# The last group of a graph kernel takes bias times sd on VectorE, with the last stages in a new order

### Which function is being tuned?

```python
# x is (16, 512, 128), adj is (512, 512)
def L0(x):                                  # eight linear steps
    h = x @ fc_in_w.T + fc_in_b
    for _ in range(8):
        h = h + dt * (alph * 0.5 * (adj @ h - h) + h @ w_eff - h + x)
    return h
def L1(x):                                  # x scaled by row sums of adj and of a softmax
    parts = [x, s*x, s*s*x, s*x, s*s*x, a*x, a*a*x]
    return concat(parts, axis=2) @ W + b
x = layernorm(x + L0(x))
x = layernorm(x + L1(x))
```

### Which lines change?

In the last group VectorE multiplies the bias by sd and adds the product of W in two instructions, as in the other groups. The diagonals, the matmuls with them and the copy are gone, with their buffers and semaphores. The order of the stages from the end of group 2 on is another (before, `sd1` of POOL was an entry of the same list).

```diff
@@ -110,9 +110,6 @@
         fcw_in = sb("fcw_in", [P, D])
         b_in = sb("b_in", [P, 1])
         RF = sb("RF", [P, I3, J3, D])
-        spent = RF[:, :, :, :].rearrange("p i j d -> p (i j) d")
-        sd_diag = spent[:, 0:4, :].rearrange("p (u b) d -> p u b d", u=2)
-        plain = spent[:, 4:8, :].rearrange("p (u b) d -> p u b d", u=2)
         binom = sb("binom", [P, STEPS + 1])
         Qc = sb("Qc", [P, I3, 2, NV])
         Qrow = sb("Qrow", [3 * KS, D])
@@ -188,7 +185,6 @@
             sem, ("wide_made", "mixed", "tail_taken", "adapt_sum", "res_full"))
         sq2_done, ss2_step, rt2_done, nr2_step, out_ready = map(
             sem, ("sq2_done", "ss2_step", "rt2_done", "nr2_step", "out_ready"))
-        diag_made, plain_taken = map(sem, ("diag_made", "plain_taken"))
         stored = [sem(f"stored{i}") for i in range(NT)]
 
         L = G - 1
@@ -231,26 +227,27 @@
...
-                 ("splitxT", 15), ("R", 14, 1), ("O2", 3, 3), ("ss1", 3, 2), ("R", 14, 2), ("T", 3, 1), ("nr2", 2, 2),
-                 ("nr2", 2, 3), ("R", 14, 3), ("W", 3, 0, 0), ("R", 15, 0), ("sq2", 3, 0), ("R", 15, 1),
-                 ("W", 3, 1, 0), ("T", 3, 2), ("sq1", 3, 3), ("ss1", 3, 3), ("sd1", 3, 2), ("R", 15, 2), ("R", 15, 3),
-                 ("ss2", 3, 0), ("sd1", 3, 3), ("sq2", 3, 1), ("W", 3, 2, 0), ("T", 3, 3), ("O1", 4, 0),
-                 ("ss2", 3, 1), ("sq2", 3, 2), ("O1", 4, 1), ("nr2", 3, 0), ("nr2", 3, 1), ("O1", 4, 2),
-                 ("ss2", 3, 2), ("O1", 4, 3), ("nr2", 3, 2), ("W", 3, 3, 0), ("O2", 4, 0), ("sq1", 4, 0),
-                 ("ss1", 4, 0), ("O2", 4, 1), ("T", 4, 0), ("sq1", 4, 1), ("sq2", 3, 3), ("sd1", 4, 0), ("ss1", 4, 1),
-                 ("O2", 4, 2), ("T", 4, 1), ("ss2", 3, 3), ("sq1", 4, 2), ("sd1", 4, 1), ("W", 4, 0, 0), ("T", 4, 2),
-                 ("O2", 4, 3), ("ss1", 4, 2), ("sq1", 4, 3), ("sq2", 4, 0), ("nr2", 3, 3), ("sd1", 4, 2),
-                 ("W", 4, 1, 0), ("T", 4, 3), ("ss1", 4, 3), ("ss2", 4, 0), ("sd1", 4, 3), ("W", 4, 2, 0),
-                 ("sq2", 4, 1), ("ss2", 4, 1), ("W", 4, 3, 0), ("sq2", 4, 2), ("ss2", 4, 2), ("sq2", 4, 3),
-                 ("nr2", 4, 0), ("ss2", 4, 3), ("nr2", 4, 1), ("nr2", 4, 2), ("nr2", 4, 3)]
...
+                 ("sq2", 2, 3), ("T", 3, 0), ("y1", 15), ("O2", 3, 3), ("splitxT", 15), ("ss1", 3, 1), ("nr2", 2, 2),
+                 ("sd1", 3, 0), ("ss2", 2, 3), ("R", 14, 1), ("sd1", 3, 1), ("T", 3, 1), ("R", 14, 2), ("sq1", 3, 2),
+                 ("ss1", 3, 2), ("sq1", 3, 3), ("y2", 15), ("T", 3, 2), ("W", 3, 0, 0), ("R", 14, 3), ("nr2", 2, 3),
+                 ("ss1", 3, 3), ("sd1", 3, 2), ("R", 15, 0), ("R", 15, 1), ("sd1", 3, 3), ("sq2", 3, 0),
+                 ("W", 3, 1, 0), ("R", 15, 2), ("ss2", 3, 0), ("T", 3, 3), ("R", 15, 3), ("sq2", 3, 1),
+                 ("W", 3, 2, 0), ("O1", 4, 0), ("ss2", 3, 1), ("O1", 4, 1), ("sq2", 3, 2), ("nr2", 3, 0),
+                 ("ss2", 3, 2), ("nr2", 3, 1), ("O1", 4, 2), ("O1", 4, 3), ("nr2", 3, 2), ("W", 3, 3, 0),
+                 ("O2", 4, 0), ("sq1", 4, 0), ("ss1", 4, 0), ("O2", 4, 1), ("sd1", 4, 0), ("T", 4, 0), ("sq1", 4, 1),
+                 ("ss1", 4, 1), ("sq2", 3, 3), ("O2", 4, 2), ("sd1", 4, 1), ("T", 4, 1), ("ss2", 3, 3), ("sq1", 4, 2),
+                 ("W", 4, 0, 0), ("T", 4, 2), ("ss1", 4, 2), ("O2", 4, 3), ("sq1", 4, 3), ("sq2", 4, 0),
+                 ("nr2", 3, 3), ("sd1", 4, 2), ("W", 4, 1, 0), ("T", 4, 3), ("ss1", 4, 3), ("ss2", 4, 0),
+                 ("sd1", 4, 3), ("W", 4, 2, 0), ("sq2", 4, 1), ("W", 4, 3, 0), ("ss2", 4, 1), ("sq2", 4, 2),
+                 ("nr2", 4, 0), ("ss2", 4, 2), ("sq2", 4, 3), ("nr2", 4, 1), ("ss2", 4, 3), ("nr2", 4, 2),
+                 ("nr2", 4, 3)]
@@ -513,9 +510,6 @@
                 act.wait_ge(wide_made, at + 1)
                 if at:
                     act.wait_ge(res_full, mix_before(g, u, at))
-                if g == L:
-                    nc.scalar.activation(plain[:, u % 2, :, :], MIX_BANKS[mix_set(g, u)][0][:, :, 0:D],
-                                         ACT.Copy).then_inc(plain_taken, 1)
                 tail_v, parts = MIX_BANKS[mix_set(g, u)][1], adapt[mix_set(g, u)]
                 for m, factor in enumerate((a1, a2)):
                     last = nc.scalar.activation(parts[:, m, :, :], tail_v[:, :, m * D:(m + 1) * D],
@@ -613,16 +607,6 @@
                     Z0[:, t, :, :], Z0[:, t, :, :],
                     g_bias[:, t, :].unsqueeze(1).to_broadcast([P, GB, D]), ALU.add).then_inc(base_full, 1)
 
-            def deviation1(g, u):
-                if g == L:
-                    pool.wait_ge(sd1_step, NORM1 * (NT * g + u + 1))
-                    if u >= 2:
-                        pool.wait_ge(wide_made, w_at[("W", g, u - 2, 0)] + 1)
-                    for b in range(SIZES[g]):
-                        last = nc.gpsimd.tensor_scalar(sd_diag[:, u % 2, b, :], ident[:, :], sd[0][:, u, b:b + 1], None,
-                                                       ALU.mult)
-                    last.then_inc(diag_made, 1)
-
             def mix(g, u, half):
                 at = w_at[("W", g, u, half)]
                 r = unit(res, g, u)[:, 2 * half:2 * half + 2, :]
@@ -635,7 +619,7 @@
                 nc.gpsimd.tensor_tensor(r, r, parts[:, 0, :, :], ALU.add).then_inc(res_full, 1)
 
             run({"Ah": a_split, "W": mix, "wpa": wp_add, "wp": wp_low, "splitx": split_x,
-                 "splitxT": split_xT, "O1": outer1, "base": base, "sd1": deviation1})
+                 "splitxT": split_xT, "O1": outer1, "base": base})
 
         @block.vector
         def _(dve):
@@ -921,20 +905,17 @@
                     dve.wait_ge(coef_done, 1)
                 if earlier(q) is not None and half == 0:
                     dve.wait_ge(out_ready, earlier(q) + 1)
-                if g < L and half == 0:
+                if half == 0:
                     dve.wait_ge(sd1_step, NORM1 * (q + 1))
                 dve.wait_ge(wide_made, at + 1)
-                if g < L:
-                    for t in range(2):
-                        b = 2 * half + t
-                        last = v.scalar_tensor_tensor(unit(res, g, u)[:, b, :], bias_c[:, :], sd[0][:, u, b:b + 1],
-                                                      pair[:, t, 0:D], ALU.mult, ALU.add)
-                    last.then_inc(mixed, 1)
-                    dve.wait_ge(mixed, MIX * at + 1)
-                else:
-                    dve.wait_ge(plain_taken, u + 1)
-                v.scalar_tensor_tensor(r, pair[:, :, D:2 * D], s1[:, u:u + 1], r if g < L else plain[:, u % 2, :, :],
-                                       ALU.mult, ALU.add).then_inc(mixed, 1 if g < L else 2)
+                for t in range(2):
+                    b = 2 * half + t
+                    last = v.scalar_tensor_tensor(unit(res, g, u)[:, b, :], bias_c[:, :], sd[0][:, u, b:b + 1],
+                                                  pair[:, t, 0:D], ALU.mult, ALU.add)
+                last.then_inc(mixed, 1)
+                dve.wait_ge(mixed, MIX * at + 1)
+                v.scalar_tensor_tensor(r, pair[:, :, D:2 * D], s1[:, u:u + 1], r,
+                                       ALU.mult, ALU.add).then_inc(mixed, 1)
                 dve.wait_ge(mixed, MIX * at + 2)
                 v.scalar_tensor_tensor(r, pair[:, :, 2 * D:3 * D], s2[:, u:u + 1], r,
                                        ALU.mult, ALU.add).then_inc(mixed, 1)
@@ -1184,12 +1165,8 @@
                 pair, tail_v = MIX_BANKS[mix_set(g, u)]
                 for t in range(2):
                     weights = [unit(a, g, u)[:, 2 * half + t, :] for a in hT]
-                    three(pe, pair[:, t, 0:PW], weights, [a[:, 0:PW] for a in WC], True, g < L)
+                    three(pe, pair[:, t, 0:PW], weights, [a[:, 0:PW] for a in WC], True, True)
                     last = three(pe, tail_v[:, t, :], weights, [a[:, PW:NP5 * D] for a in WC], True, True)
-                if g == L:
-                    pe.wait_ge(diag_made, u + 1)
-                    for t in range(2):
-                        last = pe.matmul(pair[:, t, 0:D], sd_diag[:, u % 2, t, :], bias_c[:, :], start=False, stop=True)
                 last.then_inc(wide_made, 1)
 
             run({"A2": power2, "A3": power3, "vec": vec, "vback": vec_back,
```

### What did one profiled run look like?

The page is one execution under the profiler, slowest core; times in us unless marked ns, Lnnn a source line. Parts: engine busy times, 40 slices in busy tenths (PEclk is TensorE's granted clock), DMA queues, the critical chain, the costliest instruction groups (busy, mean ns, idle before and its releaser), DMA issues.

```text
span 406.8 us, 6072 instructions
## 1 busy us (share of the span) xinstructions
PE 391.2 (96%) x2099; PEld 344.1 (85%) x2099; DVE 236.9 (58%) x687; ACT 178.1 (44%) x497; POOL 150.2 (37%) x169
## 2 busy tenths in 40 slices
PE   7999999999999999999999999999999999999980
PEld 3678978799888989998888999988899999999980
DVE  7777444246326667553366754633576575758885
ACT  5625331233525345252433445342354634545564
POOL 2325210424750353423632235415421236423462
PEclk9999999999999999999999999999999999999996
DMA  7800210011010001110300202010000100010101
GB/s 247 268 2 1 77 53 0 18 61 53 0 52 2 1 2 30 50 52 0 105 0 2 77 1 79 27 53 0 2 26 0 34 21 27 0 53 2 41 15 52
DMA packets 16374, 16.11 MB, mean 40 GB/s; under 512 B 1564, under 2 KB 11036, under 8 KB 16344
## 3 DMA queue, kind: packets, MB, share of 16 engines
q1 hardware_dynamic: 16056, 15.20, 12.0%
q10 hardware_dynamic: 288, 0.52, 0.3%
HBM read 11.53 MB, written 4.19 MB: 39 GB/s over the span
## 4 chain that ended last, share of the span: by engine, by line
PE 88%; DVE 6%; ACT 2%; issue 1%; DMA 1%; POOLq 0%; SPq 0%; POOL 0%; ACTq 0%; DVEq 0%
PE left L288 14%; PE left L290 14%; PE left L289 14%; PE right_pair L288 9%; PE right_pair L290 8%; PE right_pair L289 8%; PE wide L288 4%; PE wide L290 4%; PE wide L289 4%; PE tail L290 2%; PE tail L289 2%; PE tail L288 2%; PE turn L1169 1%; DMA Z<-in_adjT 1%; ACT late L545 1%
## 5 line engine op out<-in xcount | busy, mean ns | idle before, releaser
L631 POOL TENSOR_TENSOR adapt<-adapt 128x256 f32<-128x256 f32 x32 | 23.6, 739 | 110.2 <-ACT adapt L521 110.0
L589 POOL TENSOR_TENSOR x_lo<-x_in,x_hi 128x512 fp32r<-128x512 f32 x15 | 19.5, 1301 | 55.7 <-ACT x_hi L458 55.6
L864 DVE TENSOR_TENSOR Z<-right_pair,g_bias 128x128 f32<-128x128 f32 x48 | 13.9, 290 | 32.2 <-ACT Z L481 31.7
L600 POOL TENSOR_TENSOR y0T_lo<-xt_in,y0T_hi 128x512 fp32r<-128x512 f32 x16 | 21.1, 1322 | 29.0 <-ACT y0T_hi L465 29.0
L480 ACT ACTIVATE Z_hi<-right_pair 128x128 fp32r<-128x128 f32 x64 | 17.5, 273 | 30.8 <-PE right_pair L290 30.6
L521 ACT ACTIVATE adapt<-tail,a 128x256 f32<-128x256 f32 x60 | 24.9, 467 | 12.1 <-PE tail L290 12.0
L288 PE MATMUL left<-U_hi,A3T_hi 128*128 128x512 f32 (+1 forms) x80 | 28.3, 354 | 0.0
L606 POOL TENSOR_TENSOR U_lo<-Z,U_hi 128x512 fp32r<-128x512 f32 (+1 forms) x20 | 21.4, 1076 | 18.4 <-ACT U_hi L488 18.4
L288 PE MATMUL left<-Z_hi,A3T_hi 128*128 128x512 f32 (+1 forms) x80 | 28.0, 350 | 0.0
L290 PE MATMUL left<-U_hi,A3T_lo 128*128 128x512 f32 (+1 forms) x80 | 28.0, 350 | 0.0
L290 PE MATMUL left<-Z_hi,A3T_lo 128*128 128x512 f32 (+1 forms) x80 | 28.0, 350 | 0.0
(11 more groups left out here) (261 smaller groups left out, 1197.3 us busy)
## 6 DMA issues: line engine op xcount, KB each, us to landing
xt_in<-in_xT SPq DMA_DIRECT2D x16, 256.0 KB, 3.0
x_in<-in_x SPq DMA_DIRECT2D x15, 256.0 KB, 3.0
out<-late SPq DMA_DIRECT2D x12, 256.0 KB, 2.4
late<-in_adjP SPq DMA_DIRECT2D x4, 256.0 KB, 5.7
out<-late SPq DMA_DIRECT2D x8, 128.0 KB, 1.8
Z<-in_adjT SPq DMA_DIRECT2D x3, 256.0 KB, 4.9
x_in<-in_x ACTq DMA_DIRECT2D x1, 256.0 KB, 2.9
Z<-in_adjT ACTq DMA_DIRECT2D x1, 256.0 KB, 4.8
```

Of the source, the lines that this page charges most:

```text
L589: nc.gpsimd.tensor_tensor(xs[1][:, n % 2, :, :].rearrange("p t d -> p (t d)"), x_in[:, n % GB, :], f32(xs[0][:, n % 2, :, :].rearrange("p ...
L600: nc.gpsimd.tensor_tensor(yT[0][1][:, n % 2, :], xt_in[:, n % GB, :], f32(yT[0][0][:, n % 2, :]), ALU.subtract).then_inc(xts_low, 1)
L631: nc.gpsimd.tensor_tensor(parts[:, 0, :, :], parts[:, 0, :, :], parts[:, 1, :, :], ALU.add).then_inc(adapt_sum, 1)
```

### What were the times without the change?

| | |
|---|---|
| median of three runs | 408.79 us (408.61 to 408.86) |
| profiled execution | 408.72 us, span 406.8 us |
| PE busy | 391.2 us, 96% |
| DVE busy | 236.9 us, 58% |
| ACT busy | 178.1 us, 44% |
| POOL busy | 150.2 us, 37% |
| PE in the last three of 40 slices | 9, 8, 0 tenths |
| DVE in the last three of 40 slices | 8, 8, 5 tenths |

### Faster or slower?

The edit hardly moved the run time (-0.42%).

The changed kernel takes 406.89 us (median of 6 runs, 406.57 to 407.39) against 408.7 us of the kernel before, timed beside it: a ratio of 0.9958, 95% interval 0.9946 to 0.9969, or 1.7 us less. The granted clock of TensorE is 0.99 in both profiles, so it does not explain the difference.

A forecast was written before the change was run, and what follows sets the result against it. TensorE bounds the kernel almost to the end, then VectorE in the last group: 15.8 us, less 2.02 us copy waits and about 1.2 us small waits, plus 2.4 us new pairs, gives 15.0 us; forecast 407.9 us, range 406.7 to 409.2.

The forecast's parts named there:

- the term that made up the forecast: Last group, VectorE's row: 15.8 us before, 15.0 us with the change, so 0.8 us less.
- The step that failed first: Before the last group: TensorE's closable gaps sum to about 1 us, so the reorder can win or lose little there.
- The step that failed second: Last group, VectorE: without waits and stretches it needs 12.6 us, with 2.4 us of new pairs 15.0 us.
- The estimate of 1.2 us: Last group, VectorE: about 1.2 us of small waits and stretched instructions, besides the 2.02 us of copy waits, goes.
- the prediction's own case against itself: VectorE keeps small waits and TensorE gains a half-microsecond gap in groups 2 and 3: about 409.7 us; slower had chance 0.18.
- a new gap on TensorE: Groups 2 and 3, within the case for about 409.7 us: a reordered stage opens half a microsecond on TensorE.
- VectorE binds the last group: Last group: with diagonals, products and copies gone, the path becomes VectorE's own row of instructions, 15.0 us.
- taking the diagonal off TensorE's path: Group 4, TensorE: its last product ends at about 395.7 instead of 397.5 us, without the 1.2 us diagonal wait.

### Why was the prediction right in its direction and range, and wrong in where the gain comes from?

The prediction said 407.9 us, 0.9 us faster, between 406.7 and 409.2 us; the kernel took 406.89 us, 1.7 us less than the 408.7 us beside it. The direction and the range held, but that the time fell inside the range was luck: the term that made up the forecast came to nearly nothing, and terms that the sum left out brought the gain.

- **The main cause is the new order of the stages ahead of the last group.** With this order alone, up to the last group's second outer products, and the diagonals and copies kept, the kernel took 407.33 against 408.85 us, 1.4 us less. TensorE, which is busy almost without a break in these groups, begins the last group 1.0 us earlier. In the kernel before it had stood for 0.69 us in front of a W (the product with the weights) of group 2 and for 0.46 us in front of an R (an inner product) of batch 15; both gaps are gone. One of them was tried by itself: with a single stage of VectorE moved behind the half of W that it had delayed, the kernel took 408.29 against 408.81 us, 0.5 us less. The second gap was not tried. Its cause is read from the trace alone: ScalarE ran eight scalings of the output, 2.46 us, just ahead of the copies that the R waited for.
- **The step that failed first**: the prediction read these gaps, about 1 us, called what the reorder can win there small, and left it out of the sum. Beside a forecast gain of 0.8 us it was the larger term: VectorE's row of the last group, which the sum counted from 387.6 us in both kernels, begins 1.7 us earlier in the changed one (at 386.01 us, in a profile that ran 0.16 us late before the two orders part). With the order ahead of the last group alone, the 1.0 us by which TensorE begins that group earlier grew to 1.4 us within it, and all of that arrived at the end. There a third gap of TensorE, 0.39 us in front of a tile that it turns, went too. In the stretch from 371 to 388 us VectorE's small steps had been stretched by 1.4 us in all, and with that order by under 0.1 us. That the third gap went because of these steps is read from the traces, not tried.
- **The step that failed second**: the sum of VectorE's own instructions. The prediction let 2.02 us of waits for ScalarE's copies and an estimated 1.2 us of small waits and stretches go, and 2.4 us of new work come, for 0.8 us. The 2.02 us went and the 2.4 us came. The estimate of 1.2 us had the right size, since four small steps were stretched by 1.09 us there and one small wait took 0.07 us, but the change gave them no reason to go: in both kernels each such step ends with a sum of POOL, and those sums remain. In the changed kernel three small steps are stretched by 0.78 us in all, and VectorE's row from its first step of W in the last group to its last reciprocal takes 15.7 us, not the 15.0 us forecast; before it was 15.8 us. With the new arithmetic alone and the old order the kernel took 408.94 against 408.85 us: no gain. That is one half of the prediction's own case against itself, in which VectorE keeps its small waits. The other half, a new gap on TensorE, turned out the other way.
- **What the last group gives after all is 0.4 us, from arithmetic and order together.** The new arithmetic with only the last group reordered took 408.36 against 408.85 us: the small steps that make sd now run while ScalarE makes its part of the turned tile, and two waits of 0.22 us go. With the old arithmetic the new order of the last group costs 0.8 us instead: the new order in full, with diagonals and copies kept, gained 0.6 us (408.20 against 408.81 us) and not 1.4 us, as VectorE then waited 3.23 instead of 2.03 us for the copies.
- **That VectorE binds the last group held, in part.** Without the four pairs of bias times sd, 2.4 us of its work, the changed kernel took 406.28 against 408.85 us of the kernel before. That is 2.5 us less, where the whole change gives 1.7 us, so only 0.8 us of the 2.4 us shows (0.7 us by the profiles). The rest turned into 0.80 us of waits for ScalarE and longer stretches beside POOL.
- **That taking the diagonal off TensorE's path would let its last product end earlier** held: with the arithmetic alone its last W ends at 395.75 instead of 397.54 us, as forecast (395.7 us), and in the changed kernel, with the new order, at 394.30 us. It brought nothing by itself: VectorE's last reciprocal came no earlier, and ahead of the last W TensorE now waited 1.21 us for VectorE, where it had waited 1.2 us for POOL's diagonal at the end of that W.

### What carries over to other kernels?

When a change has two parts, a new way to compute something and a new order around it, give each its own term in the sum, and count the gaps of the engine that is full: about 1 us of them was here worth more than the rewritten part. Waits that were replaced by as much work on the same engine gained nothing here; what helped was an order in which that engine had other work while it would wait. The new order of the last group gained 0.4 us with one arithmetic and cost 0.8 us with the other, so each combination has to be timed.

### What did the runs show of the hardware?

Small steps of VectorE grow beside POOL. A 128x2 step of two tiles on VectorE takes 0.16 us, and up to 0.7 us when it begins while POOL adds or subtracts two tiles. Behind 300 us ten small steps (128x2 or 128x4) of the kernel before and seven of the changed one last at least 0.1 us longer than usual, and each of them ends within 0.04 us of the end of an instruction of POOL. Two places from the timeline of the kernel before:

```profile
376.59 0.74 POOL L606 TENSOR_TENSOR U_lo<-Z,U_hi 128x256 fp32r<-128x256 f32 x1 [0.45 <-ACT U_hi L488]
376.66 0.68 DVE L956 SCALAR_TENSOR_TENSOR quo<-var,inv 128x2 f32<-128x2 f32 x1
...
378.85 1.44 POOL L606 TENSOR_TENSOR U_lo<-Z,U_hi 128x256 fp32r<-128x256 f32 x2 [1.52 <-ACT U_hi L488]
...
379.64 0.66 DVE L959 TENSOR_TENSOR sd<-quo,root 128x2 f32<-128x2 f32 x1
```

The first step ends at 377.34 us and POOL's instruction at 377.33 us, the second step at 380.30 us and the second of POOL's two at 380.29 us. In the changed kernel a large step that reads one tile from PSUM is not stretched by POOL's sum beside it, nor is a reduction of one tile, and the small step that comes under the next sum is:

```profile
396.35 0.72 POOL L615 TENSOR_TENSOR adapt<-adapt 128x256 f32<-128x256 f32 x1
396.59 0.48 DVE L920 SCALAR_TENSOR_TENSOR late<-right_pair,s,late 128x256 f32<-128x256 f32 x1
396.99 0.41 DVE L926 TENSOR_REDUCE ss<-hs 128x2 f32<-128x256 f32 x1
397.22 0.72 POOL L619 TENSOR_TENSOR late<-late,adapt 128x256 f32<-128x256 f32 x1
397.44 0.52 DVE L928 SCALAR_TENSOR_TENSOR var<-var,ss 128x2 f32<-128x2 f32 x1
```

The step of L928 ends at 397.96 us and POOL's sum at 397.94 us. A reciprocal, which reads one tile, keeps its 0.17 us as well (at 378.31 us in the changed kernel, under an instruction of POOL that begins at 378.17 us). The Trainium skill, page "SBUF — State Buffer", section "SBUF: two separate sides", says that VectorE and GpSimd share a pair of SBUF ports under an exclusive lock, which a VectorE instruction with two SBUF inputs contends for against a GpSimd instruction that reads SBUF; whoever starts later waits for the other's whole instruction. These rows agree: the stretched steps shown here read two SBUF tiles, while the reduction and the step on PSUM, which keep their 0.41 and 0.48 us, read one SBUF tile each. A step that adds a scalar to one tile is stretched as well (0.52 instead of 0.23 us at 388.35 us in the changed kernel, ending with POOL's sum). The Trainium skill, page "SBUF — State Buffer", section "Who interferes with whom", counts `tensor_scalar` among the operations that can take the pair in a mode with two ports; whether this step ran in such a mode, no run here shows. Beside POOL's diagonals (one tile times a scalar) the picture is less clear: with the new order and the old arithmetic two small steps took 0.38 and 0.25 us (at 383.94 and 385.95 us) without ending with POOL's instruction, and in the kernel before one kept its 0.23 us (at 385.41 us). Which steps meet a sum of POOL is a matter of the order of the stages: between 371 and 388 us the stretches sum to 1.4 us in the kernel before and to under 0.1 us in the changed one.
